# Waits by buffer in place of waits by engine, and larger stores, in a recurrent layer with a gated local-attention branch

### What does this kernel compute?

```python
xn = _layernorm(x, axis=-1)
# recurrent branch (phases 1 to 3 of the kernel)
xx  = shift(xn) - xn
xxx = xn + xx * tmx
t5  = tanh(xxx @ maa_w1).reshape(B, T, 5, 32)
m   = einsum('btfe,fec->fbtc', t5, maa_w2)
xw, xk, xv, xr, xg = (xn + xx * (tm_i + m[i]))      # i = w, k, v, r, g
r = xr @ Wr; k = xk @ Wk; v = xv @ Wv; g = silu(xg @ Wg)
decay = exp(-exp(tdecay + tanh(xw @ td_w1) @ td_w2))
# per head, over time: y = r (S + u k v'), S = decay S + k v'
s = (group_norm(y) * g) @ Wo
# gating branch (phase 4): two layers of
h = h + local_attention(shift(h) @ wqkv) @ wo
a, b = split(layer_norm(shift(h)) @ w1 + b1)
h = h + (a * gelu(b)) @ w2 + b2
# phase 5
out = x + s * silu(h)
```

### What was edited?

In phase 1, waits on all of an engine's work so far become waits on the last use of the buffer or bank that the operation writes (`G(key)`, noted by `SG(key, sem)` behind that use). In phase 2 the transposes and the first matmuls of a chunk wait for the last reader of their own PSUM banks. In the gated stage the hidden activations of one channel group are collected over all four token tiles and stored with one DMA of 512 KB in place of four of 128 KB.

```diff
         def tile_pass(it, pass2):
+            G = self.guard; SG = self.set_guard
             for ct in range(8):
-                w_pv = [(sv, None), (sl, None), (sm, None), (sst, None)]
+                w0 = G(("xx", ct)) + (self.p0_done + [...] if (it == 0 and not pass2 and ct == 0) else [])
                 p.emit("vector", ... xx ...
-                    waits=w_pv + (...), incs=[(sv, 1)])
+                    waits=w0, incs=[(sv, 1)])
                 p.emit("vector", ... xxx ...
-                    ALU.mult, ALU.add), waits=[(sv, None)], incs=[(sv, 1)])
+                    ALU.mult, ALU.add), waits=G(("xxx", ct)) + [(sv, None)], incs=[(sv, 1)])
...
-                p.emit("tensor", t5mm, waits=[(sv, xx_done), (sa, None), (self.rwkv_w, None)],
+                p.emit("tensor", t5mm, waits=[(sv, xxx_done), (self.rwkv_w, None)] +
+                       G(("t5ps", f5 % 2)), incs=[(sm, 1)])
...
+                SG(("t5ps", f5 % 2), sa)
...
-                ob = oper[fi]
+                ob = oper[fi] if not pass2 else oper[fi % 2]
                 for ct in range(8):
                     pb = self.ps[2 + ct % 2]
                     p.emit("tensor", ... m ...
-                        waits=[(sa, t5_done_a), (sv, None)], incs=[(sm, 1)])
+                        waits=[(sa, t5a_cnt)] + G(("pk", ct % 2)), incs=[(sm, 1)])
                     zb = e1b[ct % 2]
                     p.emit("vector", ... zb ...
-                        waits=[(sm, None), (sl, None), (sa, None)], incs=[(sv, 1)])
+                        waits=[(sm, None)] + G(("e1b", ct % 2)), incs=[(sv, 1)])
+                    SG(("pk", ct % 2), sv)
                     p.emit("gpsimd", ... ob ...
-                        waits=[(sv, None), (sm, None)], incs=[(sl, 1)])
+                        waits=[(sv, None)] + G(("oper", ob.offset, ct)), incs=[(sl, 1)])
+                    SG(("e1b", ct % 2), sl)
...
                     p.emit("tensor", ... td_w2 ...
-                        waits=[(sa, tw_done), (sv, None), (sl, None)], incs=[(sm, 1)])
+                        waits=[(sa, tw_done)] + G(("pk", ct % 2)), incs=[(sm, 1)])
...
-                    p.emit("tensor", kmm, waits=[(sl, oper_done - 8), (sa, None), (sv, None), (sst, None), (s_zro, zro_t)], incs=[(sm, 1)])
+                    p.emit("tensor", kmm, waits=[(sl, oper_done - 8), (s_zro, zro_t)] +
+                           G(("pk", ct % 2)), incs=[(sm, 1)])
                     p.emit("scalar", ... kf ...
-                        waits=[(sm, None)], incs=[(sa, 1)])
+                        waits=[(sm, None)] + G(("kf", ct)), incs=[(sa, 1)])
+                    SG(("pk", ct % 2), sa)
...
-                    p.emit("tensor", rmm, waits=[(sl, oper_done), (sa, None), (sv, None), (sst, None)], incs=[(sm, 1)])
+                    p.emit("tensor", rmm, waits=[(sl, oper_done)] + G(("pk", ct % 2)), incs=[(sm, 1)])
...
                         p.emit("tensor", vmm,
-                               waits=[(sl, oper_done - 16 + (fi + 1) * 8), (sa, None),
-                                      (sv, None), (sst, None),
-                                      ((sw2a if f == 2 else sw2b), 16)],
+                               waits=[(sl, oper_done - 16 + (fi + 1) * 8),
+                                      ((sw2a if f == 2 else sw2b), 16)] + G(("pwv", ts_ % 2)),
                                incs=[(sm, 1)])
...
     def phase2(self, parts=31):
...
-            p.emit("tensor", trf, waits=[(s_kk[sl_], s_kk[sl_].n), (sv, None)], incs=[(sm, 1)])
+            p.emit("tensor", trf, waits=[(s_kk[sl_], s_kk[sl_].n)] + self.guard(("p2pw0",)),
+                   incs=[(sm, 1)])
...
-                p.emit("tensor", amm, waits=[(s_rq[sl_], s_rq[sl_].n), (s_kk[sl_], s_kk[sl_].n),
-                                             (sv, None)], incs=[(sm, 1)])
+                p.emit("tensor", amm, waits=[(s_rq[sl_], s_rq[sl_].n), (s_kk[sl_], s_kk[sl_].n)] +
+                       self.guard(("Aps", bank_heads.index((bank, heads)) if False else id(bank))),
+                       incs=[(sm, 1)])
...
+                self.set_guard(("Aps", id(bank)), sv)
...
             yev_done = sv.n
+            self.set_guard(("p2pw0",), sv)
...
-            h4b = [self.ab.alloc(512) for _ in range(2)]
+            h4b = [self.ab.alloc(T) for _ in range(2)]
...
-                        hb = h4b[step % 2]
+                        hb = h4b[pi % 2]
...
-                            waits=[(sa, None), (sh4st[step % 2], sh4st[step % 2].n)], incs=[(sv, 1)])
+                            waits=[(sa, None), (sh4st[pi % 2], sh4st[pi % 2].n)], incs=[(sv, 1)])
...
+                        if tt4 == T // 512 - 1:
+                            p.emit("sync", lambda sy, i_glob=i_glob, hb=hb: sy.dma_start(
+                                out=d["h4_d"][i_glob * 128:(i_glob + 1) * 128, :],
+                                in_=hb[:, 0:T]), waits=[(sv, None)], incs=[(sh4st[pi % 2], 16)])
```

More of the change, by code:

```diff
@@ L369, in tile_pass @@
             c0g = (it * TS) // L
+            G = self.guard; SG = self.set_guard
             for ct in range(8):
-                w_pv = [(sv, None), (sl, None), (sm, None), (sst, None)]
+                w0 = G(("xx", ct)) + (self.p0_done + [
+                    (self.sem("consts"), self.c_sem_target),
+                    (self.sem("consts_v"), self.cv_sem_target)]
+                    if (it == 0 and not pass2 and ct == 0) else [])
                 p.emit("vector", lambda v, ct=ct, t0=t0: v.tensor_tensor(
@@ L382, in tile_pass @@
                     self.vecs["tmx"][:, ct:ct + 1], self.xn_view(ct, t0, TS),
-                    ALU.mult, ALU.add), waits=[(sv, None)], incs=[(sv, 1)])
-            xx_done = sv.n
+                    ALU.mult, ALU.add), waits=G(("xxx", ct)) + [(sv, None)], incs=[(sv, 1)])
+            xxx_done = sv.n
             for f5 in range(5):
                 pb = self.ps[f5 % 2]
-                po = (f5 // 2 % 2) * TS
+                po = 0
                 def t5mm(t, f5=f5, pb=pb, po=po):
@@ L395, in t5mm @@
                     return last
-                p.emit("tensor", t5mm, waits=[(sv, xx_done), (sa, None), (self.rwkv_w, None)],
-                       incs=[(sm, 1)])
+                p.emit("tensor", t5mm, waits=[(sv, xxx_done), (self.rwkv_w, None)] +
+                       G(("t5ps", f5 % 2)), incs=[(sm, 1)])
                 p.emit("scalar", lambda sc, f5=f5, pb=pb, po=po: sc.activation(
                     t5f[f5][0:32, :], pb.ap()[0:32, po:po + TS], AF.Tanh),
-                    waits=[(sm, None)], incs=[(sa, 1)])
+                    waits=[(sm, None)] + G(("t5f", f5)), incs=[(sa, 1)])
+                SG(("t5ps", f5 % 2), sa)
             fmap = {0: "tmw", 1: "tmk", 2: "tmv", 3: "tmr", 4: "tmg"}
             fs = [2, 4] if pass2 else [0, 1, 3]
-            t5_done_a = sa.n
+            t5_a = {f5: None for f5 in range(5)}
             for fi, f in enumerate(fs):
                 nmv = fmap[f]
-                ob = oper[fi]
+                ob = oper[fi] if not pass2 else oper[fi % 2]
+                t5a_cnt = sa.n
                 for ct in range(8):
@@ L432, in twmm @@
                     return last
-                p.emit("tensor", twmm, waits=[(sl, oper_done - 16), (sa, None)], incs=[(sm, 1)])
+                p.emit("tensor", twmm, waits=[(sl, oper_done - 16)] + G(("pw0",)), incs=[(sm, 1)])
                 p.emit("scalar", lambda sc: sc.activation(tw[0:64, :], self.pw[0].ap()[0:64, 0:TS],
                                                           AF.Tanh), waits=[(sm, None)], incs=[(sa, 1)])
+                SG(("pw0",), sa)
                 tw_done = sa.n
@@ L445, in tile_pass @@
                         bias=self.vecs["tdecay"][:, ct:ct + 1]),
-                        waits=[(sm, None)], incs=[(sa, 1)])
+                        waits=[(sm, None)] + G(("ld", ct)), incs=[(sa, 1)])
+                    SG(("pk", ct % 2), sa)
                     for cc_ in range(TS // L):
@@ L451, in tile_pass @@
                             self.cc[0.0].broadcast_to([128, L]), 0.0, ALU.add, ALU.add),
-                            waits=[(sa, None), (sv, None)], incs=[(sv, 1)])
+                            waits=[(sa, None)] + G(("q", ct, cc_)), incs=[(sv, 1)])
                     p.emit("vector", lambda v, ct=ct: v.tensor_copy(
                         qlb, q[:, ct * TS + L - 1: (ct + 1) * TS: L]),
-                        waits=[(sv, None), (sa, None)], incs=[(sv, 1)])
+                        waits=[(sv, None)] + G(("qlb",)), incs=[(sv, 1)])
                     p.emit("scalar", lambda sc, ct=ct, c0g=c0g: sc.activation(
@@ L459, in tile_pass @@
                         waits=[(sv, None)], incs=[(sa, 1)])
+                    SG(("qlb",), sa)
                 for ct in range(8):
@@ L469, in kmm @@
                         return last
-                    p.emit("tensor", kmm, waits=[(sl, oper_done - 8), (sa, None), (sv, None), (sst, None), (s_zro, zro_t)], incs=[(sm, 1)])
```

(76 more changed lines are left out.)

2 lines of the change are left out of this document (removed).

### What did one profiled run look like?

One profiled execution on the slowest core, in us unless ns is written; L12 is line 12 of the kernel. 1 busy time (PEld: TensorE's weight loads), 2 busy tenths in 40 slices (PEclk: granted clock), 3 DMA queues, 4 the chain that ended last, 5 costly groups with the idle time before them and its releaser, 6 DMA issues.

```text
span 5819.5 us, 41821 instructions; the slowest of 8 cores (5787.3 to 5819.5 us)
## 1 busy us (share of the span) xinstructions
PE 2517.2 (43%) x11904; PEld 1152.5 (20%) x11904; DVE 2032.2 (35%) x4831; ACT 750.7 (13%) x1566; POOL 392.8 (7%) x450
## 2 busy tenths in 40 slices
PE   1333333333444111133434441996643444289751
PEld 1111111111111111011111110442211111034320
DVE  4333333322222565632433345221243334512233
ACT  2111111110000000001121121110012122111010
POOL 0111111111111011100000000000000000000000
PEclk9955555556666555566656655998765665599875
DMA  5000000011000211123000001324200000042324
GB/s 126 8 8 8 8 8 8 8 18 26 15 15 15 60 27 37 28 53 66 1 0 1 0 1 22 75 57 102 54 0 0 1 1 1 4 89 56 84 54 166
DMA packets 173406, 189.93 MB, mean 33 GB/s; under 512 B 69408, under 2 KB 131232, under 8 KB 173152
## 3 DMA queue, kind: packets, MB, share of 16 engines
q1 hardware_dynamic: 140224, 131.80, 7.3%
q0 software_dynamic: 32960, 55.48, 5.8%
HBM read 181.91 MB, written 60.82 MB: 42 GB/s over the span
## 4 chain that ended last, share of the span: by engine, by line
PE 40%; DVE 26%; issue 10%; ACT 9%; DMA 8%; POOL 5%; DVEq 1%; SPq 1%; ACTq 0%; POOLq 0%
PE ps L1235 9%; PE ps L1287 5%; PE ps L958 4%; POOL arena_b L418 3%; PE pw L1046 3%; ACT arena_b L1053 3%; DVE arena_f L414 3%; PE pw L536 3%; PE ps L391 2%; PE ps L486 2%; PE ps L466 2%; DVE arena_f L1010 2%; DMA arena_b<-w2p 2%; DMA arena_f<-s_d 2%; PE ps L1117 1%
## 5 line engine op out<-in xcount | busy, mean ns | idle before, releaser
L1235 PE MATMUL ps<-arena_b 128*128 128x512 bf16 x2816 | 614.3, 381 | 88.3 <-DMA arena_b<-w1p 84.1
L1235 PEld LDWEIGHTS ps<-arena_b 128*128 128x128 bf16 x2816 | 276.1, 98 | 428.7 <-issue 101.6
L1287 PE MATMUL ps<-arena_b 128*128 128x512 bf16 x1408 | 313.8, 387 | 101.8 <-DMA arena_b<-w2p 101.8
L414 DVE SCALAR_TENSOR_TENSOR arena_f<-ps,arena_f 128x256 f32<-128x256 f32 x320 | 154.9, 484 | 479.8 <-POOL arena_b L418 294.2
L1250 DVE SCALAR_TENSOR_TENSOR arena_b<-ps,arena_f,arena_b 128x512 bf16<-128x512 f32 x176 | 132.1, 751 | 538.0 <-ACT arena_b L1245 484.6
L418 POOL TENSOR_TENSOR arena_b<-arena_f,arena_b 128x256 bf16<-128x256 f32 x320 | 208.5, 652 | 1564.9 <-DVE arena_f L414 1563.8
L1046 PE MATMUL pw<-arena_b 64*128 64x128 bf16 (+1 forms) x448 | 187.7, 423 | 278.4 <-ACT arena_b L1053 273.0
L958 PE MATMUL ps<-arena_b 128*128 128x512 bf16 x768 | 231.3, 472 | 134.1 <-DVE arena_b L949 134.1
L409 PE MATMUL ps<-arena_b 32*128 32x256 bf16 x320 | 114.4, 357 | 336.4 <-DVE arena_f L414 326.6
L391 PE MATMUL ps<-arena_b 128*32 128x256 bf16 x640 | 123.6, 358 | 312.0 <-DVE arena_b L380 271.1
L1053 ACT ACTIVATE arena_b<-pw 128x128 bf16<-128x128 f32 (+1 forms) x448 | 196.0, 439 | 415.3 <-PE pw L1046 415.2
(11 more groups left out here) (168 smaller groups left out, 3384.1 us busy)
## 6 DMA issues: line engine op xcount, KB each, us to landing
h_d<-arena_b SPq DMA_DIRECT2D x176, 128.0 KB, 1.7
arena_b<-h_d SPq DMA_DIRECT2D x16, 1408.0 KB, 7.1
arena_f<-x SPq DMA_DIRECT2D x32, 512.0 KB, 4.5
arena_b<-w1p POOLq DMA_DIRECT2D x4, 3072.0 KB, 22.3
arena_b<-w2p POOLq DMA_DIRECT2D x4, 2816.0 KB, 22.2
arena_b<-w1p POOLq DMA_DIRECT2D x4, 2560.0 KB, 26.6
arena_b<-rq_d SPq DMA_DIRECT2D x16, 512.0 KB, 5.0
s_d<-arena_f SPq DMA_DIRECT2D x16, 512.0 KB, 2.7
```

The lines of the kernel that those rows point to most:

```text
L414: p.emit("vector", lambda v, ct=ct, zb=zb, pb=pb, nmv=nmv: v.scalar_tensor_tensor(zb, pb.ap()[:, 0:TS], self.vecs[nmv][:, ct:ct + 1], xx[: ...
L1235: last = t.matmul(pb.ap()[:], wb[:, k * 1536 + (2 * pi + agi) * 128: k * 1536 + (2 * pi + agi) * 128 + 128], z1[:, k * T + tt4 * 512: k * ...
L1287: last = t.matmul(pb.ap()[:], wb2[:, k * C + ctO * 128: k * C + ctO * 128 + 128], hs[:, k * 512:(k + 1) * 512], start=(k == 0), stop=(k == ...
```

### How long did it take before?

| what | us |
|---|---|
| time before, two runs | 5824.2 and 5948.26 |
| the profiled execution's own time | 5821.09 |
| its span on the slowest core (core 7) | 5819.5 |
| TensorE busy | 2517.2 (43%) |
| VectorE busy | 2032.2 (35%) |
| ScalarE busy | 750.7 (13%) |
| GpSimd busy | 392.8 (7%) |
| matmuls of the gated stage's first product (L1235), busy, idle before them | 614.3, 88.3 |
| its 176 stores of 128.0 KB, median from issue to landing | 1.7 |

### What happened to the run time?

Run time went down by 13.5%.

| | before | after |
|---|---|---|
| median time, us | 5838.55 (10 runs) | 5041.08 (11 runs) |
| ratio of the times, 95% interval | 1 | 0.865 (0.8621 to 0.8678) |
| span on the slowest core, us | 5819.5 | 5054.7 |
| median core, first transpose of phase 2 starts at, us | 1904.4 | 1183.5 |
| last VectorE operation of phase 2 starts at, us (slowest core) | 2555.7 | 1752.6 |

The kernel takes 13.5% less time, some 790 us. In some executions, whatever the kernel, the cores of one die run some per cent longer at a lower granted clock; medians here are of all executions, ratios leave those out. Phase 1 starts at 123 us in both, so the first transpose of phase 2 dates its end: phase 1 gave 721 us. Phase 2 gave 80 us more (649.0 us from its first transpose to its last VectorE operation before, 569.0 us after). In the later stages the median core took about 20 us longer.

A forecast was written before the change was run, and what follows sets the result against it. The prediction took the kernel, where the change acts, as bound by hand-overs between engines, with no engine full. Its terms summed to 631 us, taking 5,821 us undisturbed to a likeliest 5,190 us, range 5,080 to 5,290 us.

The forecast's parts named there:

- inner mix loop: Phase 1: a step falls from 1.44 us to about 0.73 us, GpSimd's limit; 320 steps x 0.71 us give 227 us.
- k projection: Phase 1: of 117.4 us idle over 64 groups nearly all, 110 us, goes.
- waits of a tile for stores: Phase 1: a new tile's waits, 81.4 us in the first pass and 15.2 us in five later tiles, give about 100 us.
- five tanh groups: Phase 1: their waits on ScalarE, 32.3 us in thirteen tiles, give 40 us in sixteen.
- v and g projections: Phase 1: their waits, 31.9 us in five tiles, give about 45 us in eight.
- decay loop, r loop, tile start: Phase 1: decay and r loops stay mostly serial; 5 us a tile, 40 us, for them and matmuls started early.
- phase 2: TensorE transposes and multiplies while VectorE ends the chunk before; 4.6 us in each of 15 chunks, 69 us.
- stores of the gated stage: Gated feed-forward stage: fewer, larger stores lie beside pace-setting matmuls; nothing, or a few us of loss.
- The rival: GpSimd and VectorE slow each other, projections' TensorE clock falls, late stores delay feed-forward: 5,850 us; chance within 2% 0.02.

### Why was the prediction right in its direction and mechanism and too small in its size?

**The main cause.** The time fell because, in phase 1, waits for everything an engine had done became waits for the last use of one buffer: with the new phase 1 alone the kernel took 5132.71 us (ratio 0.8741, 0.8632 to 0.885), and phase 2 began 721 us earlier. Phase 2's earlier transposes and matmuls brought 80 us more. The larger stores brought nothing: alone they gave a ratio of 1.0009 (0.9969 to 1.0049), and in the trace they cost some 9 us.

The forecast, 5,190 us with a range of 5,080 to 5,290 us, had 631 us of gain; 5041.08 us were measured, 39 us below the range. The two phases gave 801 us, of which the later stages took about 20 us back. Term by term:

| part | forecast, us | measured, us | from |
|---|---|---|---|
| inner mix loop, 320 steps | 227 | 232 | that loop alone |
| k projection | 110 | 159 | that loop alone |
| waits of a tile for stores | 100 | 97 (88 to 101 by core) | that wait alone removed |
| five tanh groups | 40 | 55 | traces: waits for ScalarE 40.9 us before, 0.2 us after; matmuls busy 123.6 and 109.2 us |
| v and g projections | 45 | 67 | traces: busy and idle 146.2 + 50.9 us before, 129.2 + 1.2 us after |
| decay loop, r loop, tile start | 40 | 104 | traces: 43, 38 and 23 us |
| phase 2 | 69 | 80 | traces |
| stores of the gated stage | 0 | -9 | traces: with the stores alone, and after the change |

The six parts of phase 1 add up to 714 of its 721 us. Two steps of the forecast were too small: it took away idle time and kept every matmul as long as it was, and it gave a lump without rows to the loops that it called serial.

**Right: the inner loop.** The forecast read a step of 1.44 us as 0.48 us of VectorE and 0.96 us of waiting for GpSimd, and GpSimd, with two buffers, as the limit at 0.73 us. With that loop's waits changed alone a step took 0.69 us and phase 2 began 232 us earlier. The rival, that GpSimd and VectorE would slow each other, had nothing to it: 652 and 484 ns an operation, as before. The Trainium skill, page "SBUF — State Buffer", section "SBUF: two separate sides", says that the two share a port pair as an exclusive lock, which against a reading GpSimd operation concerns VectorE operations with two SBUF inputs or in a two-port mode; this VectorE operation has one tensor in SBUF and one in PSUM, and the trace agrees.

**Right: the waits for stores.** They were read from the rows that name them and came out within a few us. The largest single piece, 31.8 us, was at the change of passes, where the stores stood beside the load of the next weights.

**Mis-sized: the k projection, and with it every term of matmuls.** The forecast took away the idle time between the k projection's groups of eight matmuls, 1.7 us each, and kept the groups as long as they were, 1.86 us. With that loop's wait changed alone, eight groups took 9.87 us in place of eight times 3.58 us, and phase 2 began 159 us earlier, not 110: the idle time gave 117 us, and the matmuls, busy 77.6 us in place of 119.4 us, the other 42 us. The last four of a tile's eight groups fell from 1.87 to 1.03 us once TensorE no longer stood still 1.7 us after each. The granted clock was 0.50 over this loop before; in the changed kernel it was 0.50 from 513.8 to 517.0 us and 1.00 from 518.0 to 524.4 us, the lower and the higher of the engine's two levels, 1.2 and 2.4 GHz. In the changed kernel the r groups still show both: the first comes directly behind the k groups, the next one after 3.58 us of waiting and two small matmuls. TensorE's timeline there, without the small matmuls:

```profile
513.82 9.56 PE L471 MATMUL ps<-arena_b 128*128 128x256 bf16 x64 [1.41 <-ACT arena_f L446]
523.39 1.03 PE L495 MATMUL ps<-arena_b 128*128 128x256 bf16 x8
...
528.70 1.86 PE L495 MATMUL ps<-arena_b 128*128 128x256 bf16 x8
...
532.43 1.87 PE L495 MATMUL ps<-arena_b 128*128 128x256 bf16 x8
```

The Trainium skill, page "TensorE: Matmul & The Clock Gate", section "Part 1: The HAM clock gate", has these two levels, the lower after idleness and the higher under sustained work; the rows agree. The v and g projections gained in the same way: their 512 matmuls were busy 17 us less (146.2 and 129.2 us), beside the 49.7 us of waiting that went. (Here the sum also read its row low: 31.9 us of waiting in five tiles are 51 us in eight, not 45.) The tanh groups, five groups of matmuls at the start of each tile, lost the 40 us of waiting for ScalarE that the forecast read from their row, and 14 us of matmul time beside it. That the clock in the projections would fall, as the forecast's rival had it, is the opposite of what came: phase 1's matmuls were busy 103 us less in all (682 and 579 us).

**Mis-sized: the lump for the decay loop, the r loop and the tile start.** It was an estimate of 5 us a tile with no rows under it, and was 104 us, not 40: in a tile of the first pass the decay loop fell from 20.4 to 15.1 us and the r loop from 34.3 to 29.5 us, eight times each, and the tile's start from 9.1 to 7.6 us, sixteen times. One part of it was not thought of at all: the change also removes waits of VectorE on its own last operation. Put back into the changed kernel in two places, they made phase 2 begin 33 to 40 us later on six cores, though such a wait is for the operation directly before on the same engine. Another part is the decay loop, of which the forecast said that it stays serial: it does, but TensorE no longer stands in its chain (ScalarE's exponential waited 24.1 us for it before and 5.7 us after), and a step fell from 2.48 to 1.77 us; with VectorE's own waits put back it took 2.06 us. In the r loop a step fell from 4.28 to 3.73 us, because TensorE no longer waits 0.41 us for VectorE's last copy of the step before ahead of its group of eight matmuls (23.4 us in all before, nothing after).

The Trainium skill, page "VectorE: DVE Perf Modes", section "The DRAIN you can't avoid", says of eight copies in a chain that "the semaphore costs nothing extra here". The operations of this case differ: a pair took 1.12 us with the wait and 0.92 us without. The measurement decides, for these operations; the same section also says that an operation that is not held starts earlier, which is what the trace shows without the wait.

**Nearly right: phase 2.** A chunk was forecast 4.6 us shorter and fell by 5.1 us on average (40.7 to 35.6 us): besides the idle time ahead of them, the four mask operations, with no wait between them, run closer together, 2.48 us for four of 0.69 us.

**Where some of it went.** Phase 1 and 2 gave 801 us, and the median of the core spans fell by 778 us (5805 to 5027 us). Of what the stages behind lost on the median core, 9 us are the larger stores, which the forecast gave nothing "or a few us of loss where one buffer is used twice in a row": the matmuls of the gated stage's first product took 313.9 and 313.2 us in its two layers, in place of 309.3 and 308.7 us, and 313.4 us in each with the stores alone. VectorE waits once a layer for the store of a buffer that is used twice in a row (9.6 us in the changed kernel's first layer), and TensorE behind it 5.3 us. Another 5 us are the stretch behind the second layer (198.2 in place of 193.6 us), which was as long with the new phase 1 alone (199.3 us); its cause stays open. On two cores, the slowest one among them, the last matmul stage of the second layer took some 20 us more: 227 and 229 us, against 207 to 208 us on the six others and 205 to 208 us before. With the new phase 1 alone it was so on two other cores (232 and 233 us), so it is not the stores. The granted clock over the stage was 0.79 and 0.78 on the two cores and 0.88 on the six others (with the new phase 1 alone 0.76 and 0.77, and 0.88 on two others). What lowers the clock there stays open.

### What carries over to other kernels?

Where an engine's row names another engine as the releaser for longer than its own work, and two buffers stand ready, waiting for the buffer's last use gives what the row says. Three things come on top and belong in the sum: matmuls that no longer stop between groups may run at the higher clock level, so they are priced at the rows of that level (in the kernel before, the tanh groups of a tile already took 1.86 us at first and 1.03 us later) and not at their old length; a wait of VectorE on itself is not free; and a larger store held in the same two buffers is waited for where one buffer is used twice in a row. A loop whose matmul group still waits for the engines behind it, as the r loop here, keeps both its gaps and the lower level.

### What did the runs show of the hardware that was not expected?

- A VectorE operation with no wait on the one before starts while that one is ending: 0.40 us after the start of a 0.48 us operation, against 0.58 us with the wait. Four mask operations of phase 2 took 2.48 us in a row, though one alone took 0.69 us.
- The five tanh groups of a tile start at the lower clock level (1.86 us a group) and end at the higher (1.04 us); in a tile in which they started 1.4 us later they took 6.17 us in all and not 7.21 us, and that tile of the second pass stayed at 44.3 us.
- A store of 512 KB that is issued beside a load of 2 x 2 MB of weights took 30.4 us from issue to landing and kept the engine that waited for it for 31.8 us, against 5.6 us to landing (median) and about 7 us of waiting for the same store without such a load.
